# The output stage of a hybrid conv/attention kernel, spread over 1.8 turns with its units in series

## The edit

The unit of work of attn1 is now a chunk: one pair of heads for all four token tiles of a unit (128x512), two chunks a block, four blocks a group. A chunk's keys lie in 32 partitions with only two heads spread (`klp`), so its products contract 32 rows, and the two chunks of a block alternate on two row groups and two banks. All chunks of a group go in series through banks 4 and 5; bank 6 is for transposes and projections, bank 7 for the network, whose two halves take turns in it. The output stage of a group now runs from 3 slots before its turn (slot -3) to slot 44, so the network runs beside the next group's attn1; `groups_at` lists which groups are at work in a slot. The last group has a plan of its own, with banks 0 to 5. The last layer is written as 4 column groups of 3 columns per tile instead of 96 repeated columns. `fin` and `mk` have two buffers each, loops over the first group's iterations are unrolled, and GpSimd's work is issued by slot as well.

```diff
-        SIM = ((0, 1, 4, 5), (0, 1, 4, 5))
-        EXP, TRANSPOSE, ATTN_COPY, ATTN, NORM_O = 1, 2, 2, 3, 3
-        O_SLOT, PROJECT, ADD_Y, NORM = (10, 10), (11, 11), (11, 12), (14, 14)
-        DECODE, FEATURES = 15, 17
-        NET = (18, 19, 20, 21, 22, 23)
+        usual = Plan((-3, 3, 9, 15), (9, 21), (14, 25), (13, 25), 26, (28, 29), [(30 + 2 * n, 31 + 2 * n) for n in range(LAYERS - 1)],
+                     (42, 43), 44, ((4, 5), (4, 5), (4, 5), (4, 5)), (7, 7))
+        at_end = Plan((-3, 0, 2, 4), (6, 10), (10, 14), (13, 13), 15, (17, 17), [(18 + n, 18 + n) for n in range(LAYERS - 1)],
+                      (24, 24), 25, ((4, 5), (0, 1), (4, 5), (2, 3)), (0, 1))
+        plans = [usual] * (GROUPS - 1) + [at_end]
+        def groups_at(turn, slot):
+            if turn == GROUPS - 1:
+                return [(GROUPS - 2, SLOTS + slot), (GROUPS - 1, slot)]
+            return [(g, (turn - g) * SLOTS + slot) for g in (turn - 1, turn, turn + 1) if 0 <= g < GROUPS]
...
-                def sim1(g, un, t):
-                    eng.matmul(ps_b[un][t % 2][:, :], b_q[:, un, t * P:(t + 1) * P], klblk[:, un, t // 2, :, :],
-                               start=True, stop=True).then_inc(s_sm[un], 1)
+                def sim1(g, b):
+                    un, half = divmod(b, 2)
...
+                    for t in range(UT):
+                        for i in range(2):
+                            r = slice((2 * half + i) * CT, (2 * half + i + 1) * CT)
+                            ins = eng.matmul(chunk_bank(g, b, i)[:, t * P:(t + 1) * P], b_q[r, un, t * P:(t + 1) * P],
+                                             klp[r, un, t // 2, :, :], start=True, stop=True, skip_group_check=True)
+                            if t == UT - 1:
+                                ins.then_inc(s_sm, 1)
...
                 def results(g, half):
...
                     for t in range(HALF):
-                        ins = eng.matmul(ps_b[half][1][:, t * WIDE:(t + 1) * WIDE], src[:, half, t * P:(t + 1) * P],
-                                         wide(fwl[:, :]), start=True, stop=True, skip_group_check=True)
+                        o = (half * HALF + t) * PACK
+                        for j in range(P // CT):
+                            rows = slice(t * P + j * CT, t * P + (j + 1) * CT)
+                            ins = eng.matmul(ps_n[j * CT:(j + 1) * CT, o:o + PACK], src[:, half, rows], fwl[:, :],
+                                             start=True, stop=True, skip_group_check=True)
...
+                def output(turn, slot):
+                    for g, T in groups_at(turn, slot):
+                        plan = plans[g]
+                        for b in range(4):
+                            if T == plan.sims[b]:
+                                sim1(g, b)
+                        for b, i in chunks_at(T, g, 2):
+                            attn1_by_landmark(g, b, i)
+                        for b, i in chunks_at(T, g, 3):
+                            attn1_w(g, b, i)
+                        for un in range(2):
+                            if T == plan.o[un]:
+                                o_by_channel(g, un)
+                            if T == plan.o[un] + 1:
+                                out_project(g, un)
+                        for half in range(2):
+                            if T == plan.features[half]:
+                                features(g, half)
+                            for n in range(LAYERS - 1):
+                                if T == plan.net[n][half]:
+                                    layer(g, half, n)
+                            if T == plan.results[half]:
+                                results(g, half)
```

More of the change, by code:

```diff
@@ L35 @@
 SG = LM + D
-WIDE = 96
 VS = 2 * D + 1
@@ L1040, in build @@
         s_wb = sems("wblk_ready", 2)
[L1041 to L1053, removed]
+        s_kb = sem("keys_spread")
+        s_sm = sem("sim1_ready")
+        s_mx = sem("sim1_max")
+        s_sub = sem("sim1_less_max")
+        s_e1 = sem("exp1_done")
+        s_t1 = sem("attn1_by_landmark")
+        s_t1c = sem("attn1_copied")
+        s_o = sem("o_ready")
+        s_ri = sem("o_reciprocal")
+        s_on = sem("o_normed")
+        s_or = sem("o_and_residual")
+        s_ot = sem("o_by_channel")
+        s_oc = sem("o_copied")
+        s_pr = sem("o_projected")
+        s_ty = sem("projection_added")
+        s_mv2 = sem("t2_moments")
+        s_bve = sem("b_variance_eps")
         s_br = sem("b_rstd")
         s_xd = sem("t2_normed")
+        s_xn = sem("t2_normed_whole")
         s_sum = sem("t2_and_norm_added")
-        s_bve = sem("b_variance_eps")
+        s_fs = sem("decode_steps")
+        s_fe = sem("finish_steps")
+        s_mk = sem("mask_ready")
         s_ft = sem("features_ready")
@@ L1124, in _ @@
                     load_q(un, un)
[L1125 to L1133, removed]
+                next_a(1)
+                next_a(2)
+                for turn in range(-1, GROUPS):
+                    for slot in range(SLOTS if turn < GROUPS - 1 else LAST_SLOT):
+                        for g, T in groups_at(turn, slot):
+                            for un in range(2):
+                                if g < GROUPS - 1 and T == plans[g].sims[2 * un + 1] + 1:
+                                    next_q(g, un)
+                            if T == plans[g].finish:
+                                store(g)
+                    next_a(turn + 3) if turn >= 0 else None
+                for parity in range(2):
+                    eng.wait_ge(s_os[parity], 16 * GROUPS // 2)
             @block.tensor
@@ L1146, in product, with begin @@
                     ins.then_inc(done, 1)
-                def begin(g, first=False):
-                    for q, (un, pr) in enumerate(quarter):
+                def begin(g, quarters):
+                    for q in quarters:
+                        un = quarter[q][0]
                         if q % 2 == 0:
@@ L1152, in begin @@
                             eng.wait_ge(s_aw[un], g + 1)
-                            if not first:
+                            if g > 0:
                                 eng.wait_ge(s_wb[un], g)
-                            eng.nop(nofuse=True)
                         product(aw, aw, q, s_s0)
@@ L1185, in attn1_by_landmark @@
[L1185 to L1196, removed]
+                        eng.wait_ge(s_kb, g * 2 + un + 1)
@@ new lines, in sim1 @@
+                    if plans[g].banks[b][0] < 4:
+                        for wu in range(2):
+                            eng.wait_ge(s_wb[wu], GROUPS)
+                    else:
+                        back = 2 if plans[g].banks[b - 1] == plans[g].banks[b] or b == 0 else 4
+                        if c >= back:
+                            eng.wait_ge(s_on, c + 2 - back)
+                    for t in range(UT):
[5 more added lines that the diff above has]
+                                ins.then_inc(s_sm, 1)
@@ new lines, in attn1_by_landmark, with attn1_w @@
+                def attn1_by_landmark(g, b, i):
+                    c = chunk_no(g, b, i)
+                    eng.wait_ge(s_e1, c + 1)
+                    for t in range(UT):
+                        ins = eng.transpose(chunk_bank(g, b, i)[:, t * P:(t + 1) * P],
+                                            e1[:, c % ER, t * P:(t + 1) * P], ident[:, :])
+                    ins.then_inc(s_t1, 1)
+                def attn1_w(g, b, i):
+                    un, half = divmod(b, 2)
+                    c = chunk_no(g, b, i)
+                    eng.wait_ge(s_t1c, c + 1)
+                    eng.wait_ge(s_wb[un], g + 1)
+                    for t in range(UT):
@@ L1242, in results @@
-                    ins.then_inc(s_hl[half], 1)
[L1244 to L1249, removed]
-                            attn1_by_landmark(g, un, t)
-                        for t in tile_at(un, slot, ATTN):
-                            attn1_w(g, un, t)
-                        if slot == O_SLOT[un]:
-                            o_by_channel(g, un)
-                        if slot == PROJECT[un]:
-                            out_project(g, un)
-                        if slot == FEATURES:
-                            features(g, un)
-                        if slot in NET:
-                            layer(g, un, NET.index(slot))
@@ L1262, in output_end @@
-                def output_end(g, following):
-                    for un in range(2):
-                        results(g, un)
-                    if following:
-                        begin(g + 2)
-                def turn(g, following):
-                    for k in range(ITERS):
-                        iteration((g + 1) * ITERS + k + 1, lambda j: output(g, 4 * k + j))
-                    output_end(g, following)
-                def nothing(slot):
-                    pass
-                begin(0, True)
@@ L1279, in _ @@
-                with eng.Fori(1, ITERS + 1, 1) as k:
-                    iteration(k, nothing)
```

(141 more changed lines are left out.)

340 lines of the change are left out of this document (174 added, 166 removed).

## The program it belongs to

```python
attn1 = softmax(q @ k_l^T)        # per head: 256 tokens x 64 landmarks
attn2 = softmax(q_l @ k_l^T);  attn3 = softmax(q_l @ k^T)
attn2_inv = moore_penrose_pinv(attn2)          # 6 iterations of 64x64 products
out = attn1 @ attn2_inv @ (attn3 @ v) + conv33(v)     # conv over tokens, per head
t = t + ln(t) * omega + out @ w_out + b_out
# network: decode 4 nibbles of ln(t) by argmax, 7 layers of 40x40 (relu between) on
# 2 positions per token, round and clip the result, add 2 * one_hot(result) * mask
t = t + ffn(ln(t))
```

## Where the time went without the edit

| | |
|---|---|
| time, median of 3 runs | 917.45 us (917.26 to 920.62) |
| the profiled execution, its own time | 919.08 us |
| its span | 917.3 us |
| granted TensorE clock, mean | 0.969 |
| PE busy | 805.5 us (88%) |
| PEld busy (weight loads) | 572.6 us (62%) |
| VectorE (DVE) busy | 612.0 us (67%) |
| ScalarE (ACT) busy | 429.9 us (47%) |
| GpSimd (POOL) busy | 313.9 us (34%) |

### Its profile

How to read it: one execution, slowest core, us unless ns; L and a number is a source line. 1 busy time by engine, 2 the same in 40 slices (tenths; PEclk the granted TensorE clock), 3 DMA queues, 4 the chain that set the end, 5 groups by cost and what they waited for, 6 DMA issues and landing times.

```text
span 917.3 us, 34269 instructions
## 1 busy us (share of the span) xinstructions
PE 805.5 (88%) x14618; PEld 572.6 (62%) x14618; DVE 612.0 (67%) x2231; ACT 429.9 (47%) x937; POOL 313.9 (34%) x497
## 2 busy tenths in 40 slices
PE   3769989899999887998998998998998998998975
PEld 2436656566665533977667667668768767667542
DVE  3448868777887633787577587487487487487462
ACT  1235455445545431645545545545554555454433
POOL 2436645654665502003304304205205106106014
PEclk9979999999999898999999999999999999999998
DMA  4321111111111002010010010020020020010000
GB/s 152 83 65 60 38 36 63 45 37 48 60 38 47 26 14 54 15 25 26 2 48 26 1 49 26 2 63 12 2 71 3 2 71 4 5 45 3 25 1 23
DMA packets 50746, 32.48 MB, mean 35 GB/s; under 512 B 23468, under 2 KB 44460, under 8 KB 50604
## 3 DMA queue, kind: packets, MB, share of 16 engines
q1 hardware_dynamic: 50604, 30.41, 11.4%
HBM read 15.46 MB, written 15.21 MB: 33 GB/s over the span
## 4 chain that ended last, share of the span: by engine, by line
PE 39%; DVE 16%; POOL 2%; issue 2%; SPq 0%; ACT 0%; DVEq 0%; DMA 0%; POOLq 0%
PE psum L1143 18%; PE psum L1233 7%; PE psum L1182 4%; PE psum L1188 3%; POOL o_t L1580 2%; PE psum L1199 2%; DVE dt L1388 2%; DVE e L1416 2%; PE psum L1229 1%; PE psum L1240 1%; DVE mx L1415 1%; DVE bst L1435 1%; DVE st L1377 1%; DVE t L1432 1%; PE psum L1213 1%
## 5 line engine op out<-in xcount | busy, mean ns | idle before, releaser
L1143 PEld LDWEIGHTS psum<-dt,s2c 64*64 64x64 f32 x3072 | 114.0, 133 | 43.7 <-issue 43.6
L1143 PE MATMUL psum<-dt,s2c 64*64 64x80 f32 x3072 | 127.1, 233 | 15.3 <-DVE et L1390 15.3
L1295 ACT ACTIVATE s2c<-psum 128x256 f32<-128x256 f32 x192 | 73.8, 384 | 138.0 <-PE psum L1143 136.1
L1577 POOL TENSOR_TENSOR seen<-ones 128x1 f32<-128x1 f32 x16 | 3.1, 194 | 371.0 <-DVE o_t L1424 371.0
L1143 PE MATMUL psum<-st 64*64 64x80 f32 x3072 | 126.4, 234 | 2.4 <-DVE st L1406 1.9
L1143 PEld LDWEIGHTS psum<-st 64*64 64x64 f32 x3072 | 114.3, 135 | 18.6 <-issue 16.4
L1388 DVE SCALAR_TENSOR_TENSOR dt<-st,psum 128x256 f32<-128x256 f32 x192 | 78.8, 411 | 34.5 <-ACT s2c L1295 34.4
L1302 ACT ACTIVATE st<-psum 128x256 f32<-128x256 f32 x160 | 59.8, 384 | 54.3 <-PE psum L1143 52.6
L483 PE MATMUL psum<-pad,wconv 64*64 64x256 f32 x1152 | 78.1, 409 | 2.1 <-issue 2.1
L1182 PE MATMUL psum<-klblk,b_q 128*128 128x512 f32 x128 | 67.6, 631 | 10.2 <-DVE e L1416 10.2
L1406 DVE TENSOR_TENSOR st<-psum,et 128x64 f32<-128x64 f32 x160 | 32.7, 218 | 59.6 <-ACT st L1302 55.7
(11 more groups left out here) (200 smaller groups left out, 1594.7 us busy)
## 6 DMA issues: line engine op xcount, KB each, us to landing
xs<-in_x SPq DMA_DIRECT2D x16, 256.0 KB, 3.1
q_dram<-qsb SPq DMA_DIRECT2D x16, 256.0 KB, 2.0
a_dram<-a_st SPq DMA_DIRECT2D x16, 256.0 KB, 2.1
aw<-a_dram SPq DMA_DIRECT2D x64, 64.0 KB, 2.4
b_q<-q_dram SPq DMA_DIRECT2D x16, 256.0 KB, 2.7
out<-fin SPq DMA_DIRECT2D x8, 512.0 KB, 3.3
band<-toep SPq DMA_DIRECT2D x8, 288.0 KB, 3.4
toep<-band SPq DMA_DIRECT2D x8, 256.0 KB, 4.4
```

Source lines behind the costliest of these rows:

```text
L1143: ins = eng.matmul(ps_p[q][r, i * SG:(i + 1) * SG], lhs[r, un, pr.start + i, 0:LM], rhs[r, un, pr.start + i, :], start=True, stop=True, sk ...
L1295: eng.activation(s2c[:, un, pr, :], src[:, :, 0:LM], ACT.Copy, scale=0.25).then_inc(s_s2, 1)
```

## On the chip

New time over old: 0.9649, so faster.

The changed kernel took 885.41 us (median of 4 runs, 879.80 to 889.95), the kernel before 917.99 us (median of 4). The ratio is 0.9649, with a 95% interval of 0.9617 to 0.9682: 3.5% faster. It lies in the forecast range, 13 us above the forecast of 872 us. The profiled execution took 879.80 us, with a span of 878.0 us at a mean granted clock of 0.959 (before: 917.3 us and 0.969).

The account below looks back on a forecast made before the run. TensorE was taken to bound the kernel from 400 us on. Sim1 -33, its waits -9, last layer -7, VectorE's bursts +7, last turn -5 and +2 sum to -45 us: 872 us, range 854 to 892.

Parts of the forecast that it names:

- 33 us were taken off for sim1: In the turns, sim1's 32-row chunks issued in pairs on different row groups take 33 instead of 65.6 us: -33 us.
- bursts of VectorE: At shorter turns VectorE is about 78% busy and its bursts will be felt: +7 us.
- one for one: From 400 us on TensorE bounds the kernel, so what leaves it in the turns leaves the span, nearly one for one.
- The last layer on column groups: Network's last layer: 384 small instructions, 5.4 us, replace 84 with 96 repeated columns, 11.0 us: -7 us over all groups.
- The waits of sim1: Blocks stand six slots apart, so most of sim1's 10.2 us of waiting for VectorE's subtraction goes: -9 us.
- The end of the kernel: Last turn: earlier attention of the last group and four more banks, -5 us; previous group's network and group 0's first blocks, +2.
- The way to the other side: Row-group pairs don't overlap, sim1 saves nothing; last but one group's network delays the last group some 15 us: 925 us; slower 0.03.

## Looking back

### Why the prediction was right, and where its steps missed

The direction and the range held: 885.4 us against a forecast of 872 us (854 to 892). But 33 us were taken off for sim1, of which 10 arrived, and only 7 us were put on for bursts of VectorE, where one collision alone cost 19. Against these misses stood gains that the sum didn't have, above all a turn 0 that was 17.3 us shorter. That the forecast came within 13 us is partly luck.

**The main cause of the gain has three parts, each measured.** The kernel with the new schedule alone took 904.9 us (13 us under the kernel before), with the last layer's new form added 895.1 us (10 us more), with sim1 on row groups added, which is the whole change, 885.4 us (10 us more). No single part carries it.

**Sim1 on row groups: mechanism right, size missed.** The prediction halved sim1 from 66 to 33 us, since two chunks run side by side on TensorE, and let what leaves TensorE leave the span nearly one for one. The rows that it named for this show how long such products last, and not that two run at once. They do: a block's sim1 took 1.16 us instead of 1.95 us, and sim1 in all 41.0 us (39.0 us where the clock stayed up) instead of 66.3 us with 128 rows, so 25 us and not 33. Of these only 10 us reached the time, and 12 us in kernels where nothing else collided. There a turn got 1.9 us shorter for 3.2 us less of sim1, at the full clock in both. So the failed step is "one for one". A part is seen: with TensorE busy for 97% of these turns (293.9 of 301.5 us), it comes early enough to wait for VectorE's last step of the pseudo-inverse (`wblk`), 2.4 us in five turns instead of 0.2 us. Where the rest of the missing 6 us of these five turns went stays open. The Trainium skill, "TensorE: Matmul & The Clock Gate", in Part 3 on packing small matmuls, gives a speedup of 3.07 times for four row tiles of 32 rows and 512 columns. This trace has two at a time and 1.95 / 1.16 = 1.7 times.

**The last layer on column groups: right for TensorE.** It was forecast at 7 us; TensorE shows 12.7 to 5.9 us. With the old form put back (84 columns, sim1 on 128 rows in both kernels) the time rose by 9.8 us, of which TensorE shows 8.2 us; 84 columns took 14.0 us there, more than the 96 columns before.

**The waits of sim1: gone, but replaced.** The prediction took off 9 of the 10.2 us that sim1 waited for the subtraction. That wait did go, and with it two that the sum didn't have: 15.3 us for VectorE's combinations in the pseudo-inverse (`et`) and 9.8 us for the network's features. In their place sim1 waits 19.6 us, 17.7 of them for `o_t` (attn1's result, divided by VectorE), 2.55 us in each of six turns. The prediction had only a lump of 7 us for bursts of VectorE. What it didn't see was a collision. The new slots put `norm_t2`, VectorE's normalising of the older group, under GpSimd's 2.38 us addition into the output tile (`fin`), and VectorE stands still while that runs: `norm_t2` took 2.96 us instead of about 0.94 us. With the addition held back until VectorE has computed the output's mask, and nothing else changed, the kernel took 866.7 us: 19 us of the gain had been eaten here. The wait for `o_t` fell from 17.7 to 5.6 us, and the same 6436 products of five turns kept TensorE busy for 293.9 us at a clock of 1.00, instead of 301.1 us at 0.97. With the addition only behind `norm_t2` it took 873.4 us, and the hold moved to the next VectorE instruction with two inputs in SBUF (2.12 instead of 0.38 us). With the addition left in place and VectorE's order changed, `norm_t2` behind the division for `o_t`, it took 880.3 us, and the wait moved on to the next VectorE result. The kernel before runs the same addition beside VectorE work that reads one input from PSUM (the combinations `dt` and `et`), and those kept their 0.2 to 0.4 us. It also runs `norm_t2` and that two-input instruction beside GpSimd's own normalising (`xn`), which has one tensor input, and neither was held (8 instructions in 1.92 us, and 0.38 us).

This is what the Trainium skill says in "SBUF — State Buffer", "Who interferes with whom": VectorE and GpSimd share one pair of ports, whoever comes first has it for the whole instruction and the other is blocked, and a VectorE instruction with at most one SBUF input outside the two-port modes isn't touched. The trace agrees for the addition: the longest `norm_t2` instruction took 2.327 us beside one of 2.38 us, and PSUM readers weren't held. By the same rule one would expect a hold beside `xn` too, which also reads SBUF; none was measured, and the measurement decides: here the hold came only from the GpSimd instruction with two inputs. That `norm_t2` (tensor_scalar, float32, SBUF) can run in a two-port mode is the page's explanation; no run here shows the mode.

**The clock was not in the sum.** Behind the 2.55 us wait the clock fell to its lower level, 1.2 instead of 2.4 GHz, in four of six turns (0.50 of full speed from 515 to 520 us), and behind the same wait at 578.8 us it stayed full. Over 360 to 800 us it was 0.98, and 1.00 with the addition behind `norm_t2`. The four runs of the changed kernel spread over 10 us, and the two slower ones have the lower clocks (0.946 and 0.948; 0.959 in the others). On how low activity throttles TensorE the Trainium skill has Part 1 of "TensorE: Matmul & The Clock Gate": activity releases the throttle and idling brings it back. Here the trace agrees for the falls named, which stand behind idle time of TensorE, and the turn at 578.8 us shows that such a gap doesn't always bring one.

**The end of the kernel: sign missed.** It was forecast 5 us shorter, with 2 us put on for the older group's network in it and for group 0's early blocks; it got 3.5 us longer (55.5 to 59.0 us from the last iteration product to the end). The last group's attention does start earlier, but the network of the group before lies in the same slots: from 821 to 840 us the clock was 0.64, and the last group's features were ready at 858.0 us, while TensorE took them at 859.93 us, behind the older network's last hidden layer, which it began at 859.19 us. What the prediction left out outweighs this. Turn 0 is 17.3 us shorter in the trace (14.4 us with the schedule alone), since in a deeper schedule the first turn has no network yet. The older network's 12 layer steps that move to the end, 0.8 to 0.9 us each, seem to fill time in which TensorE had waited (7.0 us for the features alone before); no run separates that.

**The way to the other side** that the prediction named, row groups that don't overlap and a last group delayed by 15 us, didn't come: sim1 overlaps, and the end grew by 3.5 us. Its 925 us are also 5 us more than 872 + 33 + 15.

### What to carry to other kernels

When work of one group is moved beside another's, list what every engine does in the new slot, GpSimd too. In this kernel a long two-input GpSimd instruction did no harm beside VectorE work that reads PSUM; one semaphore wait that moved it there was worth 19 of 885 us. Don't count a shorter matmul in full even when TensorE is the bottleneck: here, with TensorE 97% and VectorE 77% busy, 25 us less of sim1 brought 12 us. Look for the next result that will be late. A deeper software pipeline shortens the first turn and lengthens the end, and the two needn't be equal: here it was 17.3 us against 3.5 us.

### What the runs showed of the hardware

- A VectorE instruction that meets GpSimd's addition of two SBUF tensors waits until the addition ends: 2.327 us beside 2.38 us. It was seen on `norm_t2` (a tensor_scalar; four took 2.96 instead of 0.94 us) and on `cand` (two SBUF inputs, 2.12 instead of 0.38 us). Beside GpSimd's one-input `xn` neither was held, and VectorE instructions with an input in PSUM kept their 0.2 to 0.4 us beside the addition.
- Idle gaps of 2.55 us on an otherwise full TensorE were followed by a lower clock in four of six turns (down to 0.50 over 5 us). With gaps of 2.70 us, in the kernel with sim1 on 128 rows, it was one of six. With gaps of 0.52 us (addition moved) the clock was 1.00 from 441.88 to 743.39 us.
- Matmuls of 32 rows and 128 columns, alternating on two row groups, took 1.16 us for 16 instructions; on 128 rows 16 took 1.95 us.
